# Reordering a recommender kernel's start and two of its hand-overs

**Trace summary.** The page is one execution under the profiler, slowest core; times in us unless marked ns, Lnnn a source line. Parts: engine busy times, 40 slices in busy tenths (PEclk is TensorE's granted clock), DMA queues, the critical chain, the costliest instruction groups (busy, mean ns, idle before and its releaser), DMA issues.

```text
span 89.5 us, 1445 instructions
## 1 busy us (share of the span) xinstructions
PE 82.3 (92%) x472; PEld 68.1 (76%) x473; DVE 66.3 (74%) x180; ACT 48.5 (54%) x149; POOL 38.6 (43%) x45
## 2 busy tenths in 40 slices
PE   4969998999899899999999999999999999999920
PEld 1345667789889787898789888987898889878910
DVE  1715867999899997498549954994499969088981
ACT  1617449966793975466447644763577150980210
POOL 3575002787787787778778710000009602021110
PEclk9999999999999999999999999999999999999999
DMA  0999999999999998510000000000000000000000
GB/s 7 274 294 206 341 198 332 399 363 304 269 201 136 40 35 24 16 12 1 1 1 1 1 1 0 0 0 0 7 0 0 0 0 0 0 0 7 0 0 7
DMA packets 5288, 7.78 MB, mean 87 GB/s; under 512 B 1621, under 2 KB 2081, under 8 KB 5282
## 3 DMA queue, kind: packets, MB, share of 16 engines
q1 hardware_dynamic: 4256, 7.15, 23.4%
q0 software_dynamic: 1024, 0.54, 17.3%
q10 hardware_dynamic: 2, 0.00, 0.0%
HBM read 7.68 MB, written 0.02 MB: 86 GB/s over the span
## 4 chain that ended last, share of the span: by engine, by line
PE 76%; DVE 11%; DMA 4%; ACT 3%; issue 1%; SPq 1%; ACTq 0%; DVEq 0%
PE ps_l L778 13%; PE ps_l L780 13%; PE ps_l L781 13%; DMA fold_w_sb<-fold_w 4%; PE ps_h L732 4%; PE ps_h L733 4%; PE ps_h L739 4%; PE ps_h L743 3%; PE ps_h L740 3%; PE ps_xa L715 3%; DVE dot_sink L560 3%; PE ps_l L793 2%; PE ps_l L795 2%; PE ps_l L802 2%; PE ps_xa L724 2%; DVE h_lo L542 2%
## 5 line engine op out<-in xcount | busy, mean ns | idle before, releaser
L560 DVE SCALAR_TENSOR_TENSOR dot_sink<-ps_l,out_b 128x512 f32<-128x512 f32 x26 | 16.9, 688 | 9.8 <-PE ps_l L781 9.7
L288 POOL DMA_INDIRECT user_rows<-user_emb,emb_idx x16 | 16.6, 1036 | 13.3 <-DMA w_raw<-w 7.0
L778 PE MATMUL ps_l<-w_hi,h_hi 128*128 128x512 f32 x52 | 21.1, 405 | 0.0
L780 PE MATMUL ps_l<-w_lo,h_hi 128*128 128x512 f32 x52 | 20.5, 395 | 0.0
L781 PE MATMUL ps_l<-w_hi,h_lo 128*128 128x512 f32 x52 | 20.5, 395 | 0.0
L300 POOL DMA_INDIRECT fm_rows<-fm_user,fm_idx x16 | 15.7, 984 | 4.9 <-issue 4.9
L399 ACT ACTIVATE ps_l<-out_b 128x512 f32<-128x512 f32 x15 | 8.9, 596 | 6.5 <-DVE dot_sink L560 6.4
L781 PEld LDWEIGHTS ps_l<-w_hi,h_lo 128*128 128x128 f32 x52 | 9.8, 188 | 2.4
L542 DVE SCALAR_TENSOR_TENSOR h_lo<-ps_h,h_hi 128x512 fp32r<-128x512 f32 x16 | 10.4, 679 | 1.1 <-ACT h_hi L390 1.1
L778 PEld LDWEIGHTS ps_l<-w_hi,h_hi 128*128 128x128 f32 x52 | 9.8, 188 | 1.8
L780 PEld LDWEIGHTS ps_l<-w_lo,h_hi 128*128 128x128 f32 x52 | 9.8, 188 | 1.8
(11 more groups left out here) (121 smaller groups left out, 165.1 us busy)
## 6 DMA issues: line engine op xcount, KB each, us to landing
vis_in<-visual SPq DMA_DIRECT2D x8, 256.0 KB, 7.0
lookup_in<-lookup_inputs SPq DMA_DIRECT2D x8, 256.0 KB, 8.0
w_raw<-w SPq DMA_DIRECT2D x4, 256.0 KB, 7.5
out_b<-out_rows SPq DMA_DIRECT2D x1, 768.0 KB, 8.1
fold_w_sb<-fold_w SPq DMA_DIRECT2D x1, 512.0 KB, 3.8
user_rows<-user_emb,emb_idx POOLq DMA_INDIRECT x16, 8.2
w_raw<-hidden_w SPq DMA_DIRECT2D x1, 256.0 KB, 5.9
fm_rows<-fm_user,fm_idx POOLq DMA_INDIRECT x16
```

What stands on the lines that cost most here:

```text
L288: nc.gpsimd.indirect_dma_start(out=user_rows[:, t, :], out_offset=None, in_=user_emb, in_offset=bass.IndirectOffsetOnAxis(ap=emb_idx[:, t: ...
L560: last = nc.vector.scalar_tensor_tensor(out=dot_sink[:, tile % 4, j, :], in0=rows, scalar=0.0, in1=w3_b[:, j, :], op0=ALU.max, op1=ALU.mul ...
L778: nc.tensor.matmul(o, hi, r(w2_hi[:, k, :]), start=(k == 0 and tile < ADDED_TILES), stop=False, skip_group_check=True)
L780: nc.tensor.matmul(o, hi, r(w2_lo[:, k, :]), start=False, stop=False, skip_group_check=True)
```

**Starting point.**

| what | value |
|---|---|
| time, median of 3 | 92.11 us (92.01 to 92.55) |
| profiled execution: its time, its span | 91.95 us, 89.5 us |
| TensorE busy | 82.3 us, 92% of the span |
| VectorE busy | 66.3 us, 74% |
| ScalarE busy | 48.5 us, 54% |
| share of the chain that ended last | PE 76%, DVE 11%, DMA 4%, ACT 3% |
| granted TensorE clock, 0 to 36 us / 36 to 90 us | 1.00 / 0.99 |
| TensorE's waits, longest of each | 1.2 us for the zeros, 0.7 us for fold weights, 0.3 us for `vis_rest`, 0.3 us for `vis_lo`, 0.3 us for `h_lo`, 0.2 us for `xa_hi` |

**Reference program.**

```python
embeddings = concat([user_emb[user], hour_emb[hour], scale * tanh(gender/attribute/age_emb[...])])
second_order = 0.5 * (square(embeddings.sum(1)) - square(embeddings).sum(1)).sum(1)
fm = linear_part + second_order
vis = visual @ visu_w.T + visu_b                     # 256 -> 64
x = concat([embeddings.reshape(B, 320), vis])        # 384
x = relu(x @ w1.T + b1)                              # 384 -> 512
x = relu(x @ w2.T + b2)                              # 512 -> 512
out = softmax(fm + x @ w3.T + b3)                    # 2
```

**Change tried.** On ScalarE and VectorE the second half of the fold is rounded after the first group's visual rows and scales (VectorE: after the first scaled one-hots). Six filler matmuls behind the fold become three. The transposes of the third group (g = 2) move from ahead of the third tile's layer two into it, behind its first slice of 128 rows of `w2`. The low visual rows of the fourth group (g = 3) move on VectorE ahead of the dots of tiles 1 and 2.

```diff
@@ scalar
             fold_half_hi(0)
-            fold_half_hi(1)
             visual_hi(0, 0)
             round_scale(0, 0)
+            fold_half_hi(1)
             projection_rest(0)
@@ vector
             fold_half_lo(0)
-            fold_half_lo(1)
             visual_lo(0, 0)
             merge_scale(0, 0)
             scaled_hot(0, 0)
+            fold_half_lo(1)
             sum_projection(0)
...
                 if g == 1:
+                    visual_lo(3, 1)
                     output_dots(1)
                 output_dots(2 * g)
-                visual_lo(g + 2, parity)
+                if g > 1:
+                    visual_lo(g + 2, parity)
@@ tensor
-            def layer2(g, parity, t):
+            def layer2(g, parity, t, users=None):
...
+                    if k == 0 and users is not None:
+                        transpose_users(users)
                 last.then_inc(l2_ready, 1)
...
-            keep_warm(6, ps_l2[0][:])
+            keep_warm(3, ps_l2[0][:])
...
             lookups(0, 0)
-            transpose_users(2)
 
             for g in range(1, GROUPS - 2):
                 parity = g % 2
-                layer2(g, parity, 0)
+                layer2(g, parity, 0, users=(2 if g == 1 else None))
```

**Effect.** Run time went down by 1.2%.

| | before | after |
|---|---|---|
| median | 92.26 us (92.01 to 92.55, 4 runs) | 91.12 us (90.80 to 91.42, 4 runs) |
| ratio, 95% interval | | 0.9875 (0.9828 to 0.9922) |
| profiled execution, its span | 91.95 us, 89.5 us | 90.80 us, 88.3 us |
| TensorE busy | 82.3 us (92%) | 82.7 us (94%) |
| granted clock, 0 to 36 us | 1.00 | 1.00 |

A forecast was written before the change was run, and what follows sets the result against it. From about 12 us TensorE was taken as nearly saturated and setting the time; the start's 0 plus 0.48 and 0.5 us made 1.0 us, carried to the end: 91.1 us, range 90.6 to 91.9.

The forecast's parts named there:

- The low visual rows: Fourth projection on TensorE: low half waited for late visual rows; moved ahead of 2.4 us of dots they are ready, minus 0.5 us.
- The third transposes: Third group's transposes on TensorE: with one slice of layer two first, the rest is ready and the hole goes, minus 0.48 us.
- The start: First projection and table matmuls come about 0.6 us earlier, but first transposes still wait for gathered user rows: 0, at most 0.1 us.
- What returns: Dots, ScalarE's bank seeds and layer-one roundings come 0.6 us later, but their TensorE reader is over a microsecond away.
- The way to a slower kernel, a fallen clock: Idle ahead of first transposes lowers TensorE's clock, 2 us of matmuls take twice as long: 93.1 us; given little chance.

**Why the prediction was right or wrong.**

All times here are medians of whole executions unless a span or a start is named. Where a ratio's interval holds 1, the text says that no difference was shown.

**The main cause.** TensorE is saturated behind the start, and the wait that held it was the fourth group's projection, whose low visual rows VectorE made behind two tiles of dots. With that one VectorE move alone the kernel took 91.51 us instead of 92.12 us (ratio 0.9949, 0.9916 to 0.9981), the only part whose gain alone is clear of the noise. With the third transposes moved into the third tile as well it took 91.37 us (0.9922, 0.9888 to 0.9956). The whole change, with the reordered start, took 91.12 us (0.9875, in runs of its own). From the fourth transposes to the end of the span every profile has 55.3 or 55.4 us, so what is won before them is kept whole.

The forecast of 91.1 us met the total, but its sum of 0 + 0.48 + 0.5 us was not how the total came about. In the profile the two later parts gave 0.79 us, and the start, put at 0 to 0.1 us, gave 0.41 us. Two errors of opposite sign nearly cancelled, and that is luck.

**The low visual rows, forecast 0.5 us.** Right in place and size: alone 0.6 us in the medians, 0.5 us in the spans, 0.58 us between the first and the fourth transposes, and the low half of the projection followed the high half at 0.23 us instead of 0.73 us.

**The third transposes, forecast 0.48 us as a term that adds.** This step failed. Alone they brought 92.04 us against 92.12 us, ratio 0.9994 (0.9964 to 1.0024), no difference. The two holes were not independent: VectorE's low visual rows, which the move leaves where they were, let the fourth projection's low half start at 30.93 us against 30.98 us before, while the high half came 0.16 us earlier. The stretch from the first to the fourth transposes stayed at 22.75 us (22.72 us before). With VectorE's order changed too it fell from 22.14 to 21.94 us, by 0.20 us instead of 0.48. The medians, 91.51 and 91.37 us, do not show the difference clear of their scatter, and of the spans' 0.4 us (89.0 to 88.6 us) about half is only an earlier start in the second profile (first transposes at 11.32 us, not 11.53 us). Two reasons for the smaller size can be read off. In the kernel with both later parts the third tile began 0.23 us behind its lookups and not 0.11 us, behind VectorE's low layer-one half, which ended at 23.9 us. And the transposes inside the tile break it once more: the next matmul follows the first one behind a break at 0.28 to 0.32 us instead of 0.23 us.

**The start, forecast 0 to 0.1 us, because the first transposes wait for a gather that lands near 11.3 us.** The mechanism is seen in the timelines. With the start alone the table matmuls ended early, TensorE stood idle, and the transposes began at 11.33 us with a gather that landed at 11.3 us; 91.85 against 92.12 us (ratio 0.9983, 0.9951 to 1.0015) shows no difference. The same hole and 11.32 us stood in a profile with the old start whose fold was early. Without any gather the reordered start put the transposes at 10.54 us against 11.34 us with the old one (0.31 us of this are an earlier fold, not the order), and took 91.66 us where the old start took 92.06 us. The reordering shortens the way from the first rounding of the fold to the last table matmul by 0.86 us (from 4.41 to 3.55 us) where the first visual rows are there in time, while the prediction had about 0.6 us. With the old start taking the gather away changed nothing (92.06 against 92.04 us), since in that run's profile the transposes came at 11.34 us, right behind the table matmuls, and the gather would have been there at 10.8 us. The size of the term failed: it was too sharply bounded, since the gather is not always at 11.3 us: in the profile after the whole change it landed at 10.6 us and the transposes began at 10.98 us instead of 11.39 us, 0.41 us of that profile's 1.2 us. The fold was rounded 0.57 us later in it than in the profile before (7.32 and 6.75 us); with the old start's 4.41 us behind it the last table matmul would have come at 11.7 us by this estimate, and it came at 10.86 us. So what the reordering gives depends on which comes last in an execution, the fold or the gather. On average the start's share lies between nothing and a few tenths; the two sets of runs (91.37 us without it, 91.12 us with it) don't tell it more closely, as they were not taken together and the intervals of their ratios overlap.

The traces show 5.5 to 6.8 us from issue to landing for the first two gathers, at a mean share of the 16 DMA engines of 0.93 to 1.02 from 3 to 12 us. The Trainium skill, on the page "DMA: Bandwidth & Descriptors", section "Anatomy of one DMA — SWDGE (gpsimd) path", puts a transfer at about 2.0 us fixed plus its bytes at 436 GB/s. For 128 rows of 64 floats (32 KB) an estimate from this page is 2.1 us. Here the measurement decides: beside the other inputs such a gather took about three times as long, and it varied by over a microsecond. That the load on the DMA engines is the reason was not tried.

**What returns.** The prediction said that the delayed dots push ScalarE's bank seeds (the bias written ahead of layer two) and layer-one roundings, but that their reader on TensorE is over a microsecond away. This failed too: it looked at the layer-one roundings and the banks and not at `vis_rest` (the moved part of the fourth group's projection), which stands behind them in ScalarE's queue and which the fourth transposes wait for. After the whole change it ended at 32.77 us, and the fourth transposes came at 32.91 us, 0.20 us late. With the two later parts but the old start the hole was 0.06 us (transposes at 33.26 us, 0.29 us after the last matmul instead of 0.23 us).

**The way to a slower kernel, a fallen clock.** It did not happen. TensorE's granted clock is 1.00 in every stretch to 36 us, after the whole change and with the start alone, where 0.36 us of idle time were recorded ahead of the transposes. The pace says the same: behind that hole the layer-one matmuls of 256 columns start 0.11 to 0.12 us apart, as before.

**What to carry to other kernels.**

A hole closed on a saturated engine is worth its size only if nothing behind it waits for work that comes at its own time. Here the next wait was for VectorE's queue, so closing the first hole alone only made the second longer (from high to low half 0.84 us instead of 0.73 us). Ask of every gain what the next wait's releaser does. Follow an engine's whole queue behind a delayed instruction, down to the last small one, since the reader of that one may be the nearest. A start that waits for a transfer should be judged from several executions, because one trace may hold a quick or a slow landing. Profiles whose starts differ are compared from a common instruction on, here the first transposes, before a difference is put down to a change.

**What the runs showed of the hardware that was not expected.**

The first half of the fold is four matmuls of 256 columns on the same operands in every kernel. In the profile before they took 1.10 us, after the change 1.85 us, and with the start alone 1.68 us, with weight loads of 337 instead of 190 ns, all at a granted clock that the profile gives as 1.00. Two views of these matmuls, before and after (duration in ns min/median/max, first and last start):

```profile
L837 PE MATMUL ps_fm<-fold_w_sb,early x4: 379/380/455, 5.6 to 6.3; 128*128 128x256 f32 x4
```

```profile
L841 PE MATMUL ps_fm<-fold_w_sb,early x4: 504/634/700, 5.4 to 6.8; 128*128 128x256 f32 x4
```

It is not the new order, since these matmuls run before any instruction that the change moves; with the old start they took 1.03, 1.10, 1.27 and 1.35 us, and with the reordered start and no gather 1.05 us. It is not their own doing either, since the filler matmuls ahead of them show the same two paces. In every profile the fillers of 512 columns first start 0.43 us apart, and later 0.22 us apart. By these distances that is 1.2 and 2.3 columns per ns, the chip's two clock levels (1.2 and 2.4 GHz), though the page's granted clock reads 1.00 in both stretches. In the profile before the pace doubled at about 4.1 us, ahead of the fold; after the change it doubled at about 6.8 us, and the four fold matmuls started 0.43 to 0.49 us apart. Up to there TensorE had run matmuls from 1.2 us on without an idle time that the profile marks, in both. Why the moment differs from one execution to the next was not tried and stays open. It means that the fold ended 0.57 us later in the profile after than before (first `fold_hi` at 7.32 and 6.75 us), and that the transposes were earlier all the same.

The third visual rows were the second moving floor: they let ScalarE go on at 18.5 to 19.4 us from profile to profile, with no tie to the kernel's order that these eight profiles show.
